# Gate and up of a transformer block by Strassen's seven products, with down's weights fetched late

## What was changed

Hidden blocks 0 to 3 stay as they were. For blocks 4 to 23 the gate and up weights of a block, each split in halves along the 1024 inputs, are seen as a 2x2 matrix (a11, a12 of gate; a21, a22 of up), and two neighbouring token blocks as the second 2x2 matrix (halves of the inputs by token blocks, a pair `pr`). A unit `st` is one hidden block with one pair: seven products of four matmuls instead of eight of four. TensorE starts four products in four banks; ScalarE copies three of these to SBUF in f32, and three more products are accumulated on top of them in the same banks. GpSimd adds the copies (two f32 sums a unit), VectorE makes the four combinations and the two products with silu. The input sums are made once by VectorE (`cmb`, five of 128x2048 for each pair), the weight sums by GpSimd (five of 128x512 bf16 for each block), with three raw weight buffers in turn.

Down's weight blocks 0 to 7 are loaded early; the other 16 are loaded in three groups near the end of gate and up, where the input sums leave their room. Down's first three token tiles run together by weight block, the other thirteen as before. The first four x1 tiles are stored too, and read back when the products are done.

```diff
-GU_ORDER = ([(hc, si) for si in range(NB) for hc in range(4)]
-            + [(hc, si) for hc in range(4, NHC - 4) for si in range(NB)]
-            + [(hc, si) for si in range(NB) for hc in range(NHC - 4, NHC)])
-GU_END = {}
-SI_END = {}
-for _n, (_hc, _si) in enumerate(GU_ORDER):
-    GU_END[_hc] = _n + 1
-    SI_END[_si] = _n + 1
+GU_ORDER = [(hc, si) for si in range(NB) for hc in range(4)]
+NPL = len(GU_ORDER)
+
+
+ST_ORDER = ([(hc, pr) for hc in range(4, NHC - 2) for pr in range(2)]
+            + [(hc, pr) for pr in range(2) for hc in range(NHC - 2, NHC)])
+NST = len(ST_ORDER)
+ST_FIRST = {}
+ST_LAST = {}
+PAIR_LAST = {}
+for _n, (_hc, _pr) in enumerate(ST_ORDER):
+    ST_FIRST.setdefault(_hc, _n)
+    ST_LAST[_hc] = _n
+    PAIR_LAST[_pr] = _n
+NSUM = 5
+WD_GROUPS = [8, 6, 8, 2]
+WD_GROUP = [g for g, size in enumerate(WD_GROUPS) for _ in range(size)]
...
+    yield ("cmb", 0, 3)
+    yield ("cmb", 0, 4)
+    while n < NPL:
         yield ("gu", n)
+        if NPL - n >= 2 and n >= NPL - 4:
+            yield ("cmb", 1, n - (NPL - 4))
         n += 1
+    yield ("cmb", 1, 3)
+    yield ("cmb", 1, 4)
+    for n in range(NST):
+        yield ("st", n)
...
+        [("xs", 2048 * k) for k in range(8)]
+        + [("xt", 2048 * k) for k in range(8)]
+        + [("p", 2048 * k) for k in range(8)])]
...
+    def x_blk(pr, name):
+
+        si = 2 * pr
+        if name in ("b11", "s7"):
+            o = 4096 * si + (2048 if name == "s7" else 0)
+        elif name in ("s6", "b22"):
+            o = 4096 * (si + 1) + (2048 if name == "b22" else 0)
+        else:
+            o = 6144 * pr + 2048 * ("s1", "s3", "s4").index(name)
+            return s_xc[:, o:o + 2048]
+        return s_xt[:, o:o + 2048]
+
+    def w_blk(hc, name):
+
+        k = (hc - 4) % 3
+        if name in ("w1", "w2", "w5"):
+            o = 512 * ("w1", "w2", "w5").index(name)
+            return s_wn[k][:, o:o + 512]
+        o = 512 * ("a11", "w7", "w6", "a22").index(name)
+        return s_wr[k][:, o:o + 512]
...
+            elif ev[0] == "st":
+                n_ = ev[1]
+                hc, pr = ST_ORDER[n_]
+                b0 = 4 * (n_ % 2)
+                if n_ == ST_FIRST[hc]:
+                    pe.wait_ge(m_ws, NSUM * (hc - 3))
+                if n_ < 2:
+                    pe.wait_ge(m_xk, 5 * (n_ + 1))
+                    for b in range(b0, b0 + 4):
+                        claim(b)
+                else:
+                    pe.wait_ge(m_hs, 2 * (n_ - 1))
+
+                def product(w, x, b, first, last):
+                    for i in range(4):
+                        m = pe.matmul(bank(b0 + b), w_blk(hc, w)[:, 128 * i:128 * (i + 1)],
+                                      x_blk(pr, x)[:, 512 * i:512 * (i + 1)],
+                                      start=(first and i == 0), stop=(last and i == 3),
+                                      skip_group_check=True)
+                    m.then_inc(m_sp, 1)
+
+                product("a11", "s3", 0, True, False)
+                product("a22", "s4", 1, True, False)
+                product("w1", "s1", 2, True, False)
+                product("w6", "s6", 3, True, True)
+                pe.wait_ge(m_mc, 3 * n_ + 1)
+                product("w5", "b22", 0, False, True)
+                pe.wait_ge(m_mc, 3 * n_ + 2)
+                product("w2", "b11", 1, False, True)
+                pe.wait_ge(m_mc, 3 * n_ + 3)
+                product("w7", "s7", 2, False, True)
+
+        def down(hc, j, h):
+            m = pe.matmul(bank(2 * (j % 4) + h), h_at(hc, 128 * j, 128),
+                          s_wdt[hc][:, 512 * h:512 * (h + 1)],
+                          start=(hc == 0), stop=(hc == NHC - 1), skip_group_check=True)
+            if hc == NHC - 1:
+                m.then_inc(m_dp, 1)
+
+        pe.wait_ge(m_wd[0], 16 * WD_GROUPS[0])
+        pe.wait_ge(m_hs, 2 * (NST - 1))
+        for hc in range(8):
+            for j in range(2):
+                for h in range(2):
+                    down(hc, j, h)
+        pe.wait_ge(m_hs, 2 * NST)
+        for hc in range(8):
             for h in range(2):
-                b = 2 * (j % 4) + h
-                claim(b)
-                if j >= 4:
-                    pe.wait_ge(m_y, j - 3)
+                down(hc, 2, h)
+        pe.wait_ge(m_wd[1], 16 * WD_GROUPS[1])
+        for hc in range(8, 14):
+            for j in range(3):
+                for h in range(2):
+                    down(hc, j, h)
+        pe.wait_ge(m_wd[2], 16 * WD_GROUPS[2])
+        for j in range(3):
+            for hc in range(14, NHC):
+                if j == 0 and hc == 22:
+                    pe.wait_ge(m_wd[3], 16 * WD_GROUPS[3])
+                for h in range(2):
+                    down(hc, j, h)
+        for j in range(3, NJ):
+            if j >= 4:
+                pe.wait_ge(m_y, j - 3)
+            for h in range(2):
                 for hc in range(NHC):
-                    m = pe.matmul(bank(b), h_at(hc, 128 * j, 128),
-                                  s_wdt[hc][:, 512 * h:512 * (h + 1)],
-                                  start=(hc == 0), stop=(hc == NHC - 1))
-                m.then_inc(m_dp, 1)
+                    down(hc, j, h)
...
+        def silu11(n_):
+
+            act.wait_ge(m_cb, 4 * n_ + 4)
+            act.activation(s_g11[n_ % 2][:], s_m4[n_ % 2][:], AF.Silu, bias=0.0,
+                           scale=1.0 / 127.0).then_inc(m_s11, 1)
...
+            elif ev[0] == "st":
+                n_ = ev[1]
+                b0, e = 4 * (n_ % 2), n_ % 2
+                act.wait_ge(m_sp, 7 * n_ + 1)
+                act.copy(s_m3[e][:], bank(b0)).then_inc(m_mc, 1)
+                if n_ >= 1:
+                    silu11(n_ - 1)
+                act.wait_ge(m_sp, 7 * n_ + 2)
+                act.copy(s_m4[e][:], bank(b0 + 1)).then_inc(m_mc, 1)
+                act.wait_ge(m_sp, 7 * n_ + 3)
+                act.copy(s_m1[e][:], bank(b0 + 2)).then_inc(m_mc, 1)
+                act.wait_ge(m_cb, 4 * n_ + 1)
+                if n_ < 2:
+                    act.wait_ge(m_h, NPL)
+                act.activation(s_stg[:, 512 * e:512 * (e + 1)], bank(b0), AF.Silu,
+                               bias=0.0, scale=1.0 / 127.0).then_inc(m_s12, 1)
+        silu11(NST - 1)
...
+            elif ev[0] == "cmb":
+                pr, i = ev[1:]
+                si = 2 * pr
+                b11, b21 = xt(si, 0, 0, 2048), xt(si, 4, 0, 2048)
+                b12, b22 = xt(si + 1, 0, 0, 2048), xt(si + 1, 4, 0, 2048)
+                if i == 0:
+                    v.wait_ge(m_yc, 8 * (pr + 1))
+                if i == 3:
+                    v.wait_ge(m_up, 8 * (pr + 1))
+                    v.wait_ge(m_xk, 5 * pr + 3)
+                out, a, b_, op = ((x_blk(pr, "s1"), b11, b22, ALU.add),
+                                  (x_blk(pr, "s3"), b12, b22, ALU.subtract),
+                                  (x_blk(pr, "s4"), b21, b11, ALU.subtract),
+                                  (x_blk(pr, "s6"), b12, b11, ALU.add),
+                                  (x_blk(pr, "s7"), b21, b22, ALU.add))[i]
+                v.tensor_tensor(out, a, b_, op).then_inc(m_xk, 1)
+            elif ev[0] == "st":
+                n_ = ev[1]
+                hc, pr = ST_ORDER[n_]
+                b0, e, lo = 4 * (n_ % 2), n_ % 2, 1024 * pr
+                if n_ == 0:
+                    v.wait_ge(m_yn, NJ)
+                    for i in range(NJ):
+                        v.wait_ge(m_xs[i], 16)
+                v.wait_ge(m_sp, 7 * n_ + 5)
+                v.wait_ge(m_ps, 2 * n_ + 1)
+                v.tensor_tensor(s_m4[e][:], s_m3[e][:], bank(b0), ALU.subtract).then_inc(m_cb, 1)
+                v.wait_ge(m_sp, 7 * n_ + 6)
+                v.wait_ge(m_ps, 2 * n_ + 2)
+                v.tensor_tensor(s_m1[e][:], s_m1[e][:], bank(b0 + 1), ALU.subtract).then_inc(m_cb, 1)
+                v.wait_ge(m_cb, 4 * n_ + 2)
+                v.tensor_tensor(s_m1[e][:], s_m1[e][:], bank(b0 + 3), ALU.add).then_inc(m_cb, 1)
+                v.wait_ge(m_sp, 7 * n_ + 7)
+                v.tensor_tensor(s_m4[e][:], s_m4[e][:], bank(b0 + 2), ALU.add).then_inc(m_cb, 1)
+                v.wait_ge(m_s12, n_ + 1)
+                v.wait_ge(m_cb, 4 * n_ + 3)
+                v.tensor_tensor(h_at(hc, lo + 512, 512), s_stg[:, 512 * e:512 * (e + 1)], s_m1[e][:],
+                                ALU.mult).then_inc(m_hs, 1)
+                v.wait_ge(m_s11, n_ + 1)
+                v.tensor_tensor(h_at(hc, lo, 512), s_g11[e][:], bank(b0 + 1), ALU.mult).then_inc(m_hs, 1)
...
+        def raw_load(hc):
+            k = (hc - 4) % 3
+            g.dma_start(s_wr[k][:], dWgu[hc]).then_inc(m_gs[k], 16)
+
+        def w_sums(hc, which):
+
+            k = (hc - 4) % 3
+            a11, a12 = s_wr[k][:, 0:512], s_wr[k][:, 512:1024]
+            a21, a22 = s_wr[k][:, 1024:1536], s_wr[k][:, 1536:2048]
+            for i in which:
+                if i == 0:
+                    g.wait_ge(m_gs[k], 16 * ((hc - 4) // 3 + 1))
```

(115 more changed lines are left out.)

32 lines of the change are left out of this document (9 added, 23 removed).

## The computation

```python
def attn(X):                       # 16 heads of 64, HIDDEN 1024
    q, k, v = split(X @ Wq + bq), split(X @ Wk + bk), split(X @ Wv + bv)
    scores = einsum('bhqd,bhkd->bhqk', q, k) / sqrt(64)
    attn = softmax(where(causal, scores, -inf))
    return merge(einsum('bhqk,bhkd->bhqd', attn, v)) @ Wo + bo

def ffn(x):                        # w_gate, w_up: int32 [3072, 1024]; w_down: [1024, 3072]
    wg, wu, wd = w_gate / 127, w_up / 127, w_down / 127
    gate = einsum('bsd,hd->bsh', x, wg)
    up = einsum('bsd,hd->bsh', x, wu)
    return einsum('bsh,dh->bsd', silu(gate) * up, wd)

x = X                              # [8, 2048, 1024] f32
x = x + layernorm(attn(layernorm(x)))
x = x + layernorm(ffn(layernorm(x)))
```

## Baseline

| what | value |
|---|---|
| time, median of 2 runs | 1057.06 us (1056.95 to 1057.16) |
| the profiled execution, time / span | 1058.08 / 1056.3 us |
| span of the eight cores | 1050.6 to 1056.3 us |
| granted TensorE clock, mean of a core | 0.987 to 0.996 |
| PE busy | 979.5 us, 93% |
| ACT busy | 484.8 us, 46% |
| DVE busy | 381.2 us, 36% |
| POOL busy | 205.4 us, 19% |
| moved by DMA | 76.06 MB, mean 72 GB/s |
| gate and up, first to last matmul started | 513.5 to 880.4 us |
| down | from there to the end |

### Its profile

How to read it: one execution, slowest core, us unless ns; L and a number is a source line. 1 busy time by engine, 2 the same in 40 slices (tenths; PEclk the granted TensorE clock), 3 DMA queues, 4 the chain that set the end, 5 groups by cost and what they waited for, 6 DMA issues and landing times.

```text
span 1056.0 us, 16241 instructions; the slowest of 8 cores (1050.6 to 1056.3 us)
## 1 busy us (share of the span) xinstructions
PE 979.5 (93%) x4952; PEld 419.1 (40%) x4952; DVE 381.2 (36%) x713; ACT 484.8 (46%) x586; POOL 205.4 (19%) x401
## 2 busy tenths in 40 slices
PE   3899999999988989798899999999999999999996
PEld 1443333333333333234444444444444444444442
DVE  2633444444443445256565121121221222222222
ACT  2756777777788887976555311111111111010111
POOL 2562111112111211215544100000000100111010
PEclk9999999999999999999899999999999999999999
DMA  8615102120242111511932443333332220223321
GB/s 214 211 26 87 41 23 42 22 42 22 42 62 41 32 32 33 171 32 35 246 120 83 81 88 61 61 60 60 60 60 51 45 36 3 98 92 108 105 95 60
DMA packets 35057, 76.06 MB, mean 72 GB/s; under 512 B 12768, under 2 KB 12896, under 8 KB 34720
## 3 DMA queue, kind: packets, MB, share of 16 engines
q0 software_dynamic: 11728, 35.66, 18.5%
q1 hardware_dynamic: 22816, 39.20, 11.4%
q10 hardware_dynamic: 432, 0.17, 0.1%
HBM read 87.33 MB, written 14.94 MB: 97 GB/s over the span
## 4 chain that ended last, share of the span: by engine, by line
PE 81%; issue 6%; ACT 6%; DVE 3%; DMA 2%; POOL 2%; ACTq 0%; POOLq 0%; DVEq 0%; SPq 0%
PE ps L678 16%; PE ps L654 15%; PE ps L661 15%; PE ps L595 10%; PE ps L476 8%; PE ps L575 6%; PE ps L632 5%; ACT s_p L738 5%; PE ps L464 4%; DMA s_wv<-wv 1%; DVE s_small L800 1%; PE ps L516 1%; DMA s_x<-x 1%; DVE s_v L815 1%; POOL s_small L973 0%
## 5 line engine op out<-in xcount | busy, mean ns | idle before, releaser
L738 ACT ACTIVATE s_p<-ps,s_small 128x1024 bf16<-128x1024 f32 (+1 forms) x320 | 295.9, 984 | 82.0 <-PE ps L575 80.4
L654 PE MATMUL ps<-s_xt,s_gu 128*128 128x512 bf16 x768 | 181.4, 379 | 2.7 <-ACT s_stg L780 2.7
L661 PE MATMUL ps<-s_xt,s_gu 128*128 128x512 bf16 x768 | 181.4, 379 | 0.0
L780 ACT ACTIVATE s_stg<-ps 128x512 bf16<-128x512 f32 x96 | 57.1, 595 | 240.7 <-PE ps L654 240.7
L678 PE MATMUL ps<-s_wd,s_h 128*128 128x512 bf16 x768 | 165.9, 379 | 0.0
L950 DVE TENSOR_TENSOR s_h<-s_stg,ps 128x512 bf16<-128x512 bf16 x96 | 66.0, 688 | 262.1 <-PE ps L661 238.5
L595 PE MATMUL ps<-s_p,s_v 128*128 128x512 bf16 (+3 forms) x640 | 146.3, 351 | 4.3 <-DVE s_oab L900 2.1
L476 PE MATMUL ps<-s_xt,s_wqk 128*128 128x512 bf16 x512 | 129.5, 382 | 0.0
L575 PE MATMUL ps<-s_q,s_k 64*128 64x512 bf16 (+3 forms) x640 | 96.4, 352 | 22.6 <-ACT s_p L738 21.7
L654 PEld LDWEIGHTS ps<-s_xt,s_gu 128*128 128x128 bf16 x768 | 74.9, 98 | 92.9 <-issue 3.2
L678 PEld LDWEIGHTS ps<-s_wd,s_h 128*128 128x128 bf16 x768 | 75.1, 98 | 90.6
(11 more groups left out here) (77 smaller groups left out, 696.3 us busy)
## 6 DMA issues: line engine op xcount, KB each, us to landing
s_gu<-wgu POOLq DMA_DIRECT2D x24, 512.0 KB, 5.1
s_xs<-x SPq DMA_DIRECT2D x16, 512.0 KB, 4.2
s_r<-inv SPq DMA_DIRECT2D x64, 128.0 KB, 3.2
y<-s_xs SPq DMA_DIRECT2D x16, 512.0 KB, 2.9
s_x<-x SPq DMA_DIRECT2D x12, 512.0 KB, 9.9
s_wd<-wd POOLq DMA_DIRECT2D x24, 256.0 KB, 5.8
s_wqk<-wqk POOLq DMA_DIRECT2D x8, 512.0 KB, 6.7
s_xb<-x POOLq DMA_DIRECT2D x8, 512.0 KB, 7.1
```

The source lines that it names most:

```text
L654: m = pe.matmul(bank(bg), s_gu[:, 2048 * (hc % 4) + 128 * kc: 2048 * (hc % 4) + 128 * (kc + 1)], xt(si, kc, 0, 512), start=(kc == 0), stop ...
L661: m = pe.matmul(bank(bg + 1), s_gu[:, 2048 * (hc % 4) + 1024 + 128 * kc: 2048 * (hc % 4) + 1024 + 128 * (kc + 1)], xt(si, kc, 0, 512), sta ...
L738: act.activation(dst, src, AF.Exp, bias=nB[:, c:c + 1], scale=QSCALE).then_inc(m_ex, 1)
L780: act.activation(s_stg[:, 512 * (k % 2):512 * (k % 2 + 1)], bank(bg), AF.Silu, bias=0.0, scale=1.0 / 127.0).then_inc(m_si, 1)
```

## A guess before measuring

TensorE, busy all 180 us of a 180 us window, was taken as the bound of the rewritten stage. Sum: 1057 - 34.5 + 3 (laps) + 1.5 (Wo's end) + 3 (down) = 1030 us, range 1022 to 1046.

## On the chip

Run time went up by 0.58%.

The changed kernel takes 1065.47 us (median of 11 runs, 1062.96 to 1067.13), against 1059.09 us for the kernel before on the same chips: a ratio of 1.0058, 95% interval 1.0046 to 1.0071. It is 0.6% slower, where 1030 us was forecast. (The ratios here leave out executions in a slower state of the chip, which a few executions of every kernel show, one of the ten behind 1059.09 us among them.)

What follows compares the result with a forecast made beforehand.

Steps and rivals of the forecast that it cites:

- The matmuls saved: Gate and up, blocks 4 to 23: 1120 matmuls instead of 1280, the 160 fewer saving 34.5 us, all on the path.
- the products' own pace: Products' stage: added work runs beside TensorE's 6.04 us a unit; 3 us allowed over the stage for laps that miss.
- down's late weights: Down: 16 blocks fetched from about 7 us before its start, 1.5 us each, last near 18 us in; 3 us allowed.
- one loop on GpSimd alone: Products' stage: load landing 6.3 us plus five sums of 1.04 us, 11.5 us and gaps, just under 12.1 us.
- Its sums were priced at 1.04 us: GpSimd in the products: nine 128x512 sums a block at 1.04 us, 9.3 us of 12.1; four in f32, unpriced.
- the x1 reloads could add up to 10 us: Down: its last late block lands up to 10 us later if the four x1 reloads take their share.
- Where Wo ends: End of Wo: the input sums on VectorE lengthen the wait there by perhaps 1.5 us.
- The ten input sums: VectorE where Wo ends: each 128x2048 input sum should take some 1.2 us.
- The strongest way out that the prediction named: Products: GpSimd's loop slower than TensorE, laps near 13.8 us give back 34.5 us; kernel about 1062 us.

Runs made afterwards that it cites:

- The two moves that leave the computation whole: Changed kernel with gate and up's first loads after the last attention product and ScalarE's three copies ahead of the silu: 1044.78 us, ratio 0.9854 to the kernel before.

## Looking back

### Why the prediction was wrong

**The matmuls saved: right.** Seven products for eight save 160 matmuls of 0.216 us, 34.5 us. When the chains around them were mended, TensorE ran the products at 0.2158 us a matmul, the pace of the kernel before. The forecast's mistake is in what the rest of the kernel took back: it allowed 3 us for the products' own pace, nothing for attention and 3 us for down's late weights, and they took 20.1, 9.6 and 8.7.

**Main cause, the products' own pace.** The forecast allowed 3 us for the stage, from engine totals and from one loop on GpSimd alone (load, weight sums, next load). This is the step that failed: it never followed the waits from one unit to the next through the other engines. The loads landed in 5.1 us and that loop did not bind. Another did: GpSimd's two product sums, VectorE's second to fourth sums, ScalarE's silu of that unit, ScalarE's second copy for the next unit, GpSimd's next sum: 6.20 us a unit, where TensorE needs 6.04. It exists because in ScalarE's program the silu of the unit before stands ahead of a copy that it has nothing to do with. In every second unit GpSimd's own work, with three weight sums, took 6.44 us. So two units took 12.63 us instead of 12.08, and with the waits at both ends the stage was 259.9 us where its 1120 matmuls need 241.6. Putting the three copies ahead of that silu, with no work removed, gave 249.0 us for the stage and 1052.9 us instead of 1065.5 for the kernel. Removing the weight sums of blocks 7 to 23 from GpSimd, 5.8 us of work in each two units, gave less, 252.0 us and 1057.6. Two units then took 12.40 us, for the loop stayed closed, although GpSimd stood idle more than half of the time; of the 7.9 us that the stage gained, 3.5 are the wait for the last block's weight sums. So the order on ScalarE was the larger cause of the slow pace: without it the whole 0.55 us in each two units was gone, without the weight sums 0.23. GpSimd's load made it worse. Its sums were priced at 1.04 us from a multiplication of a tensor by itself, and in this stage took 1.16 us in bf16 and 1.26 us in f32.

**A term that was missing: attention, 9.6 us.** The forecast treated everything ahead of gate and up as unchanged. The change also issues the first loads of gate and up in the middle of attention's last head pair, right behind eight reloads of x. Transfers of the softmax denominators land in 1.6 us at the median; two small stores of them then took 4.8 and 8.6 us. The first is as slow in the kernel before (its reader follows after 5.9 us there), and TensorE does not wait for it; the second is new (1.4 us before), and TensorE waited 7.3 us for the buffer that hangs on it. The two 20 us stretches around and after that wait had a granted clock of 0.90 and 0.93 of full speed (core 5; with the wait gone, the first still showed 0.91 and the second 1.00, so the first is not the wait's doing). With those loads issued after the last attention product again, the first Wo matmul came at 460.4 us instead of 470.1, as before the change, and the kernel took 1056.9 us.

The Trainium skill, "DMA: Bandwidth & Descriptors", section "Queues, rings and completion order", says that each DMA engine takes turns between its queues but finishes a whole packet of descriptors first. By that rule a small store waits behind what the loads have in hand; the trace agrees in kind, 8.6 us with the engines 86% busy, but no run here shows the packets themselves.

**A term that was too small: down's weights, 3 us forecast, 8.7 measured.** The forecast counted the fetch of 16 blocks from 7 us before down, saw that the x1 reloads could add up to 10 us, and then took a small share of it. TensorE waited 5.1 us for the third group on one core and 8.9 us on the slowest, and the clock was the part not counted at all: the 10 us after the wait ran at 0.68 on the first core and 0.55 on the slowest. Down lost 7.6 and 11.1 us on these two cores, so an estimate from the difference is that the clock took 2.5 and 2.2 us of it. With down on the eight blocks already there, the same matmuls took 165.5 us instead of 174.2, the time of the kernel before, and the kernel 1052.3 us.

**Where Wo ends: forecast 1.5 us, 0.6 measured.** The wait there is 3.3 us instead of 2.7. The ten input sums took 1.22 us at best, as forecast (1.2), and up to 2.2 beside GpSimd's weight sums.

**The sum.** On the median core: 160 matmuls, -34.5; the rest of gate and up, +20.1 (352.7 - 367.1 + 34.5); attention, +9.6; from Wo to gate, +1.6; down, +8.7. That is +5.5 us, and the median core went from 1054.0 to 1059.2. The slowest core lost 2.6 us more, since the waits differ by core. The two moves that leave the computation whole brought 1044.8 us, 1.5% under the kernel before; with the late weights of down left out as well it was 1034.0 us, 4 us from the forecast. The kernel before took 1060.65 us beside it, so this is 26.6 us less where 27 were forecast; but it has no late weights at all, for which the forecast had allowed 3 us. So what was forecast is nearly there once these three losses are gone. The strongest way out that the prediction named, a GpSimd loop of 13.8 us a lap, was the right place but the wrong loop and too large: the loss there was half of the gain, and two others took the rest.

**Open.** How much of down's wait is the x1 reloads on the other queue, which share the engines, and how much the late issue, was not separated. Why the cores were closer together in the run without down's late loads alone, which is most of the 3 us between the sum of the three gains and their joint gain, has no cause shown; nor has the 0.9 us by which the tail was shorter without these loads. How much the products would gain from both the order and fewer weight sums was not run.

### What to carry to other kernels

When matmuls are removed from a full TensorE, walk the new loop through every engine in program order: an instruction that waits for the previous unit, set ahead of one that the next unit needs, ties the two units together even when each engine is far from full. Look also at what a change does far from its stage: a bulk load moved earlier delays small transfers that something waits for, and a buffer that comes free later makes the next stage start on loads in flight. After an idle time of TensorE look at the clock as well: here 10 us at 0.55 followed 8.9 us of waiting.

### What the hardware showed

With eight 0.5 MB reloads and three 0.5 MB weight loads in flight a 2 KB store on another queue took 8.6 us. With the eight reloads alone the read behind such a store followed it after 5.9 us for the first store and 1.4 us for the next.

TensorE's wait of 8.9 us was followed by 10 us at a mean granted clock of 0.55; without the wait the clock was 1.00 in the same stretch of down. With both moves and without the late loads, a wait of 3.1 us at the end of the products was followed by stretches of 10 us at 0.75 and 0.91.

GpSimd's sum of two different 128x512 tensors took 1.16 us in bf16 and 1.26 us in f32, its product of a tensor with itself 1.04 us. The bf16 sums took up to 2.20 us in the first blocks, beside VectorE's input sums. VectorE's product of two SBUF tensors took 684 to 686 ns in each of 40 cases without the weight sums on GpSimd, and 1.27 us in some places of the changed kernel and up to 2506 ns with the copies first, when GpSimd was at work. Its operations with one input in PSUM never took over 690 ns. These rows are of the kernel without later weight sums, and of the one with the copies first (min/median/max ns):

```profile
L1114 DVE TENSOR_TENSOR s_h<-s_stg,s_m x40: 684/685/686, 623.4 to 866.1; 128x512 bf16<-128x512 bf16 x40
```

```profile
L1113 DVE TENSOR_TENSOR s_h<-s_stg,s_m x40: 683/686/2506, 625.6 to 863.7; 128x512 bf16<-128x512 bf16 x40
```

The Trainium skill, "SBUF — State Buffer", section "SBUF: two separate sides", says that a VectorE operation with two SBUF inputs and a GpSimd operation that reads SBUF exclude each other on a shared pair of ports. The trace agrees: only the operation with both inputs in SBUF was stretched.
